# Two moves in a program order written out by hand: embedding gathers ahead of GpSimd's addition, and a small product ahead of VectorE's two large ones

## The chip, the core and the metric

The kernel runs on one core of one Trainium2 chip. The core has a matrix engine (TensorE, in the profile PE, with its weight loads PEld), VectorE (DVE), ScalarE (ACT), GpSimd (POOL) and a queue that issues transfers (SyncE, SP). Each engine runs its own list of instructions in order, and engines wait for one another through semaphores. The metric is the device time of one execution in microseconds (us).

## The reference, cut to what matters

For each of 512 samples, 40 embedding rows of 32 numbers are looked up; two layers of an attentive cross network follow, and then a small MLP.

```python
e = stack([tbl_f[ids[:, f]] for f in range(40)])        # (512, 40, 32)
res = e
for wq, wk, wv, cw in layers:                           # two layers, 200 outputs each
    phi = einsum('bfk,bgk->bkfg', e * wk, res * wq)     # per sample and k: fields f by g
    alpha = softmax(phi, over f)
    x = alpha * (e * wv)                                # scaled by the value of field f
    res = einsum('bkc,cj->bjk', x as (b, k, f*g), cw)
    outs.append(res)
z = concat(outs, axis=1).sum(over k)                    # (512, 400)
y = relu(relu([z, dense] @ W1 + b1) @ W2 + b2) @ W3
```

In the first layer g runs over the 40 fields, in the second over the 200 outputs of the first.

## The kernel before

**Tiles and turns.** Four samples by 32 values of k fill the 128 partitions; such a group is a "quad", and there are 128 quads. The main loop has one turn for each quad t, and a turn works on several quads at different stages. For quad t+4, GpSimd makes the first layer's scores (`make_phi0`, L423) and VectorE takes a bound off them (`shift0`, L592). For t+3 ScalarE takes the exps (`exp_0`, L721), VectorE sums them and takes the reciprocal (`sum_0`, L509, `rec_0`), and GpSimd scales them twice (`scale_x0`, L413 and L416). For t+2 TensorE transposes that block (`turn_x0`, L818), ScalarE copies it to SBUF, and TensorE contracts it with cw0 in two groups (`out0_of`, L891); VectorE multiplies the result by wq (`make_c`, L546, tile c1). The product c1 goes to DRAM and comes back in another layout (`store_c`, `load_u` on SP, L281 and L288) as input of the second layer. ScalarE copies the same result (`keep_out0`, L687) once c1 is made, and TensorE adds it up over k at the head of its next turn (`z0_of`, L808).

For quad t the second layer's scores are made in five parts of fields: TensorE (`phi_of`, L866) fills one PSUM tile, ScalarE takes its exps (`exp_1`, L681), and so on five times. GpSimd adds the exps of parts 0 and 1 (`add_pair`, L408, tile pair), so that TensorE has one pass fewer in the sums over f (`sums_of`, L847). For t-1 VectorE takes the reciprocal of the sums (`rec_1`, L523), TensorE spreads it to PSUM for two of the four samples (`spread_rec`, L902), and for the other two it goes by SP through DRAM (`store_rec`, `load_rec`, L268 and L275) and ScalarE copies it to PSUM (`copy_rec`, L695). VectorE multiplies the exps by it in four products (`norm`, L538, 128x2000 each); products 0 and 1 stand right behind `rec_1`, products 2 and 3 behind `make_w` (L562). TensorE sums the products by samples (`xsum_of`, L914 and L919).

**Gathers.** The 40 tables are gathered 128 samples (a chunk) at a time. The first chunk is gathered ahead of the loop. Each later chunk is gathered within 20 turns of the loop, two fields in a turn (`fetch_some`, indirect transfers on GpSimd's queue, L371): an even turn (u=0) gathers fields 0 and 1 of a group of four into `stage`, an odd turn (u=1) fields 2 and 3. At the end of ScalarE's odd turn, `major_some` waits for the four and copies them into two layouts (L644, L645). The next even turn's gather waits on GpSimd for those copies, since it writes `stage` again. There are three such stretches of 20 turns (turns 2 to 21, 34 to 53, 66 to 85), so 30 groups and 60 turns with gathers; after each stretch `prepare` transposes the new chunk (L802, L650). SP's queue stores the new chunk's rows to DRAM (`store_rows`) one turn later.

**Blocks of the second layer.** From turn 34 on each turn also does one step of the second layer's contraction for an earlier chunk (`turn_step`, `contract`, `add_z1`), called a step.

Of the kernel before, what the change touches and what calls it, by code (L numbers as in the profile page):

```python
# [34 lines left out]
def counts(n):  # L35

    return not isinstance(n, int) or n > 0


def live(t):  # L40

    return not isinstance(t, int) or 0 <= t < QUADS
# [6 lines left out]
def step_of(t):  # L49

    return not isinstance(t, int) or 0 <= t - LAG < XB * (CHUNKS - 1)
# [29 lines left out]
def cin_tower(nc, ids, tables, dense, wa, wq1, wd, cw0, cw1, w1, b1, w2, b2, w3, consts, x_scratch, out):  # L81
    with ExitStack() as ctx:
# [286 lines left out]
        def _(pool):  # L369
            def fetch(c, f, dst, done):  # L370
                pool.indirect_dma_start(out=dst, out_offset=None, in_=tables[f],  # L371
                                        in_offset=bass.IndirectOffsetOnAxis(ap=idx[:, c, f:f + 1], axis=0)
                                        ).then_inc(done, 16)
# [7 lines left out]
            def make_abc(t, u):  # L381
                pool.wait_ge(s["er_loaded"], t * 16 + 16)
                if counts(t - 1):
                    pool.wait_ge(s["x0_made"], t - 1)
                pool.tensor_tensor(abc[:, u, 0, :], er[:], w_row[:, 0, :], ALU.mult)
                pool.tensor_tensor(abc[:, u, 1:3, :], er[:].unsqueeze(1).to_broadcast([P, 2, F]),
                                   w_row[:, 2:4, :], ALU.mult).then_inc(s["abc_made"], 1)

            def make_as(t, u):
                pool.wait_ge(s["ea_loaded"], t * 16 + 16)  # L390
                if counts(t - 1):
                    pool.wait_ge(s["w_made"], t * KH - KH)
                pool.tensor_tensor(a_s[:, u, :], ea[:], ws[:].rearrange("p h f -> p (h f)"), ALU.mult).then_inc(s["as_made"], 1)

            def make_vsel(t, u):
                if counts(t - 1):
                    pool.wait_ge(s["x_summed"], t - 1)
                n = KH * Q
                dst = vsel[:, u, :].rearrange("p (b x) -> p b x", b=NB)[:, :, 0:n * K].rearrange(
                    "p b (n c) -> p b n c", c=K)[:, :, :, 0:K:NB]  # L400
                pool.tensor_tensor(dst, e_f[:, bass.ds(t * NB, NB), :].unsqueeze(3).to_broadcast([P, NB, n, F8]),
                                   wm[:].unsqueeze(1).to_broadcast([P, NB, n, F8]), ALU.mult).then_inc(s["vsel_made"], 1)

            def add_pair(t, u):
                pool.wait_ge(s["exp_made"], t * 5 + 2)
                if counts(t):
                    pool.wait_ge(s["sums_made"], t)
                pool.tensor_tensor(pair[:], ex[:, u, :, 0, :], ex[:, u, :, 1, :], ALU.add).then_inc(s["pair_made"], 1)  # L408

            def scale_x0(t, u):  # L410
                v = x0[:, u, :].rearrange("p (g f) -> p g f", f=F)
                pool.wait_ge(s["rec0_made"], t + 1)
                pool.tensor_tensor(v, v, rec0[:].unsqueeze(2).to_broadcast([P, F, F]),  # L413
                                   ALU.mult).then_inc(s["x0_scaled"], 1)
                pool.wait_ge(s["x0_scaled"], t + 1)
                pool.tensor_tensor(v, v, abc[:, u, 2, :].unsqueeze(1).to_broadcast([P, F, F]),  # L416
                                   ALU.mult).then_inc(s["x0_made"], 1)

            def make_phi0(t, u):
                if counts(t - 1):  # L420
                    pool.wait_ge(s["x0_turned"], t * 4 - 4)
                pool.wait_ge(s["abc_made"], t + 1)
                pool.tensor_tensor(x0[:, u, :].rearrange("p (g f) -> p g f", f=F),  # L423
                                   abc[:, u, 1, :].unsqueeze(2).to_broadcast([P, F, F]),
                                   abc[:, u, 0, :].unsqueeze(1).to_broadcast([P, F, F]),
                                   ALU.mult).then_inc(s["phi0_made"], 1)

            def fetch_some(t, u, chunk, i):

                done = EKF1 * (chunk - 1) + i  # L430
                if u == 0 and done:
                    pool.wait_ge(s["ekf_kept"], EKF0 + done)
                    pool.wait_ge(s["e2_kept"], EKF0 + done)
                for f in range(u * FETCH // 2, (u + 1) * FETCH // 2):
                    fetch(chunk, i * FETCH + f, stage[:, f, :], s["fetched"])

            def turn(t, u, fetched, chunk):
                if live(t + 4):
                    make_abc(t + 4, u)
                    make_phi0(t + 4, u)  # L440
                if live(t + 2):
                    make_as(t + 2, u)
                if live(t):
                    make_vsel(t, u)
                    add_pair(t, u)
                if live(t + 3):
                    scale_x0(t + 3, 1 - u)
                if fetched is not None:
                    fetch_some(t, u, *fetched)
                if isinstance(t, int) and 124 <= t < QUADS:  # L450
                    load_early(t)

            def load_early(t):

                if t == 124:
                    pool.wait_ge(s["rows_stored"], 32 * CHUNKS)
                    pool.wait_ge(s["e_turned"], CHUNKS)
                    pool.wait_ge(s["cw1_turned"], 16 * 14)
                if t == 126:
                    pool.wait_ge(s["x0_turned"], 4 * QUADS)  # L460
                    pool.wait_ge(s["out0_made"], QUADS)
                for i in {124: range(0, 3), 125: range(3, 6), 126: range(6, 14), 127: range(14, EARLY)}[t]:
                    pool.dma_start(last_cw[i], cw1_b[i]).then_inc(s["early_loaded"], 16)
# [9 lines left out]

            pool.wait_ge(s["e_kept"], 1)
            run_turns(pool, turn, prepare, unrolled=True)
            load_late()


        @block.vector
        def _(dve):  # L480
# [37 lines left out]
            def rec_1(t):  # L518
                dve.wait_ge(s["sums_made"], t + 1)
                if counts(t):  # L520
                    dve.wait_ge(s["rec_spread"], t)
                    dve.wait_ge(s["rec_stored"], t * 16)
                dve.reciprocal(rec1[:], pS).then_inc(s["rec_made"], 1)  # L523
# [18 lines left out]
            def make_c(t):  # L542
                dve.wait_ge(s["out0_made"], t + 1)
                if counts(t):
                    dve.wait_ge(s["c_stored"], t * 32)
                dve.tensor_tensor(c1[:], pO[:, 0:G], wq1_row[:], ALU.mult).then_inc(s["c_made"], 1)  # L546
# [8 lines left out]
            def make_w(t, u):  # L555

                dve.wait_ge(s["amax_made"], t + 1)
                if counts(5 * (t - 1)):
                    dve.wait_ge(s["phi_made"], t * 5 - 5)
                for h in range(KH):  # L560
                    n = F * KL
                    dve.scalar_tensor_tensor(  # L562
                        out=wphi[:, u, h * n:(h + 1) * n].rearrange("p (f k) -> p f k", k=KL),
                        in0=a_s[:, u, h * F:(h + 1) * F].unsqueeze(2).to_broadcast([P, F, KL]),
                        scalar=a_max[:, h:h + 1], in1=mask.unsqueeze(1).to_broadcast([P, F, KL]),
                        op0=ALU.subtract, op1=ALU.mult).then_inc(s["w_made"], 1)
# [28 lines left out]
            def turn(t, u, fetched, chunk):  # L595
                step = chunk is not None and step_of(t)
                if live(t - 1):
                    rec_1(t - 1)
                if step:
                    add_z1(t, chunk)  # L600
                if live(t - 1):
                    norm(t - 1, 1 - u, 0)
                    norm(t - 1, 1 - u, 1)
                if live(t + 3):
                    sum_0(t + 3, 1 - u)
                    rec_0(t + 3)
                if live(t + 4):
                    ends0(t + 4, u)
                if live(t + 1):
                    max_a(t + 1, 1 - u)  # L610
                    make_w(t + 1, 1 - u)
                if live(t - 1):
                    norm(t - 1, 1 - u, 2)
                    norm(t - 1, 1 - u, 3)
                if live(t + 2):
                    make_c(t + 2)
                if live(t + 4):
                    low(t + 4, u)
                    guard0(t + 4, u)
                    shift0(t + 4, u)  # L620
# [516 lines left out]
```

## Time and profile before

| | |
|---|---|
| median of three runs | 2997.8 us (2990.28 to 3000.4) |
| profiled execution, its own time | 2985.58 us |
| its span | 2983.7 us |
| PE busy | 2649.7 us, 89% |
| DVE busy | 2191.5 us, 73% |
| POOL busy | 2039.7 us, 68% |
| ACT busy | 1691.8 us, 57% |
| granted TensorE clock, mean | 0.955 |

The busy shares are means over the span; turns with gathers, turns without and the stretches between them differ, so the rows below go by stretches. `rec_1` (L523) runs once in each turn, so the distance between two of its starts is the length of a turn.

### The profile page before, as it was taken

To read this page: it belongs to the slowest core of one execution; us is meant where nothing else is said; L and a number is where in the kernel's file an instruction comes from. 1 tells how busy PE (TensorE), PEld (TensorE's weight loads), DVE (VectorE), ACT (ScalarE), POOL (GpSimd) and SP (SyncE) were. 2 spreads that over 40 slices of the span, in tenths; PEclk is the share of its full clock that TensorE was granted. 3 is DMA by queue.
4 is the path that set the end of the run, shared out by engine and by line. 5 is a ranking of instruction groups with operands and counts; after the bars stand their busy time and mean duration, and the time that the engine had idled before them with its cause. 6 is when DMAs were issued, how large, how long until landed. Compare 5 with 4: busy or idle time off the path is not lost.

```text
span 2983.7 us, 103244 instructions
## 1 busy us (share of the span) xinstructions
PE 2649.7 (89%) x42248; PEld 2114.8 (71%) x42248; DVE 2191.5 (73%) x2178; ACT 1691.8 (57%) x2240; POOL 2039.7 (68%) x1220
## 2 busy tenths in 40 slices
PE   0759889889999889889999989888999999999998
PEld 0647667767777777767777777777777777777766
DVE  1447777768887777777888777776888888888862
ACT  1435555556665555555666655555666666666651
POOL 6747776767777767666777677676777777777740
PEclk9979898899999999999999999998999999999999
DMA  3141111112122222222222222221222222222243
GB/s 86 31 119 52 44 51 47 49 55 57 51 65 62 60 65 62 57 63 72 72 69 69 59 66 60 59 65 51 89 66 68 73 69 66 69 69 67 68 122 93
DMA packets 204746, 196.78 MB, mean 66 GB/s; under 512 B 52745, under 2 KB 201705, under 8 KB 204666
## 3 DMA queue, kind: packets, MB, share of 16 engines
q1 hardware_dynamic: 197114, 186.38, 22.6%
q0 software_dynamic: 7168, 9.03, 1.3%
q8 instruction: 55, 0.90, 0.1%
q10 hardware_dynamic: 384, 0.26, 0.1%
q14 instruction: 25, 0.20, 0.0%
HBM read 141.22 MB, written 61.77 MB: 68 GB/s over the span
## 4 chain that ended last, share of the span: by engine, by line
PE 29%; DVE 29%; issue 15%; POOL 11%; ACT 7%; DMA 6%; SPq 1%; DVEq 1%; ACTq 1%; POOLq 0%
DVE ex L538 16%; DVE sum L509 6%; PE pF L866 5%; PE pF L818 5%; POOL x L416 4%; PE pSX L914 4%; PE pSX L847 4%; DMA stage<-tbl_dram,idx 4%; POOL x L413 3%; ACT x L721 3%; DVE wphi L562 3%; PE pO L891 3%; DVE rec L523 2%; PE pR L902 2%; PE pO L879 2%
## 5 line engine op out<-in xcount | busy, mean ns | idle before, releaser
L681 ACT ACTIVATE ex<-pF 128x1600 f32<-128x1600 f32 x640 | 964.7, 1507 | 743.5 <-PE pF L866 743.2
L538 DVE TENSOR_TENSOR ex<-ex,pR 128x2000 f32<-128x2000 f32 x512 | 1123.3, 2233 | 177.7 <-PE pR L902 128.4
L408 POOL TENSOR_TENSOR pair<-ex 128x1600 f32<-128x1600 f32 x128 | 460.1, 3594 | 547.0 <-ACT ex L681 547.0
L866 PE MATMUL pF<-xphi,wphi 32*128 32x200 f32 x10240 | 652.4, 368 | 146.7 <-ACT xqT L675 65.7
L891 PE MATMUL pO<-cw_sb,x0T 124*128 124x200 f32 (+1 forms) x3328 | 650.1, 347 | 1.3 <-ACT x0T L668 1.3
L866 PEld LDWEIGHTS pF<-xphi,wphi 32*128 32x128 f32 x10240 | 446.1, 193 | 286.0 <-issue 126.6
L891 PEld LDWEIGHTS pO<-cw_sb,x0T 124*128 124x128 f32 (+1 forms) x3328 | 571.8, 195 | 65.0 <-issue 62.9
L423 POOL TENSOR_TENSOR x<-abc 128x1600 f32<-128x1600 f32 x128 | 368.3, 2878 | 164.8 <-PE pF L818 158.1
L416 POOL TENSOR_TENSOR x<-x,abc 128x1600 f32<-128x1600 f32 x128 | 463.8, 3623 | 10.0
L914 PE MATMUL pSX<-ex,vsel 128*32 128x200 f32 x8192 | 446.5, 336 | 0.0
L523 DVE RECIPROCAL rec<-pSX 128x200 f32<-128x200 f32 x128 | 180.2, 1408 | 335.0 <-PE pSX L847 335.0
L413 POOL TENSOR_TENSOR x<-x,rec 128x1600 f32<-128x1600 f32 x128 | 368.8, 2882 | 19.9 <-DVE rec L516 13.3
L847 PE MATMUL pSX<-ex,sel 128*32 128x200 f32 x6144 | 340.1, 339 | 0.0
L914 PEld LDWEIGHTS pSX<-ex,vsel 128*32 128x32 f32 x8192 | 243.2, 110 | 80.7 <-issue 7.5
L509 DVE TENSOR_REDUCE sum<-x 128x40 f32<-128x1600 f32 x128 | 232.0, 1813 | 25.4 <-ACT x L721 25.4
L592 DVE TENSOR_TENSOR x<-x,pR 128x1600 f32<-128x1600 f32 x128 | 233.0, 1821 | 6.7 <-POOL x L423 2.1
L818 PE MATMUL pF<-cst,x 128*124 128x128 f32 (+1 forms) x1664 | 213.6, 281 | 25.6 <-POOL x L416 25.6
L847 PEld LDWEIGHTS pSX<-ex,sel 128*32 128x32 f32 x6144 | 163.5, 110 | 93.4 <-issue 62.0
L664 ACT COPY x0T<-pF 124x512 f32<-124x512 f32 x384 | 201.1, 594 | 45.9 <-PE pF L818 45.8
L562 DVE SCALAR_TENSOR_TENSOR wphi<-a_s,a_max,pR 128x640 f32<-128x640 f32 x256 | 214.1, 878 | 16.4 <-DVE a_max L552 0.2
L818 PEld LDWEIGHTS pF<-cst,x 128*124 128x124 f32 (+1 forms) x1664 | 192.4, 147 | 26.1 <-issue 20.0
L919 PEld LDWEIGHTS pSX<-ex,vsel 128*32 128x32 f32 x8192 | 179.3, 111 | 41.8 <-issue 0.6
(102 smaller groups left out, 2398.7 us busy)
## 6 DMA issues: line engine op xcount, KB each, us to landing
rec_bc<-r_rows SPq DMA_DIRECT2D x254, 200.0 KB
c_rows<-c SPq DMA_DIRECT2D x256, 100.0 KB
u<-c_rows SPq DMA_DIRECT2D x128, 200.0 KB, 2.4
cwq<-cw_b SPq DMA_DIRECT2D x96, 195.3 KB
x_scratch<-xsum SPq DMA_DIRECT2D x126, 125.0 KB, 3.2
xq<-x_scratch SPq DMA_DIRECT2D x96, 125.0 KB
r_rows<-rec SPq DMA_DIRECT2D x127, 50.0 KB, 1.9
e_rows<-ekf SPq DMA_DIRECT2D x8, 640.0 KB, 3.9
```

Of the source, the lines that this page charges most:

```text
L408: pool.tensor_tensor(pair[:], ex[:, u, :, 0, :], ex[:, u, :, 1, :], ALU.add).then_inc(s["pair_made"], 1)
L413: pool.tensor_tensor(v, v, rec0[:].unsqueeze(2).to_broadcast([P, F, F]), ALU.mult).then_inc(s["x0_scaled"], 1)
L416: pool.tensor_tensor(v, v, abc[:, u, 2, :].unsqueeze(1).to_broadcast([P, F, F]), ALU.mult).then_inc(s["x0_made"], 1)
L423: pool.tensor_tensor(x0[:, u, :].rearrange("p (g f) -> p g f", f=F), abc[:, u, 1, :].unsqueeze(2).to_broadcast([P, F, F]), abc[:, u, 0, :] ...
L509: dve.tensor_reduce(sum0[:], x0[:, u, :].rearrange("p (g f) -> p g f", f=F), AX_X, ALU.add).then_inc(s["sum0_made"], 1)
L538: dve.tensor_tensor(ex[:, u, b, :, :], ex[:, u, b, :, :], pR[:, b % 2, 0:KH * G].unsqueeze(1).to_broadcast([P, Q, KH * G]), ALU.mult).then ...
L681: nc.scalar.activation(ex[:, u, :, r, :], pF[:, :, 0:KH * G], ACT.Exp).then_inc(s["exp_made"], 1)
L818: ins = pe.transpose(pF[0:n, ch // 4, (ch % 4) * P:(ch % 4 + 1) * P], x0[:, u, ch * ROWS0:ch * ROWS0 + n], ident)
L847: ins = pe.matmul(pS[K * b:K * b + K, :], sel[:, h, :], src, start=(r == 2 and h == 0), stop=(r == Q - 1 and h == KH - 1), skip_group_chec ...
L866: ins = pe.matmul(pF[:, b, h * G:(h + 1) * G], wphi[K * b:K * b + K, u, n:n + P], xphi[K * b:K * b + K, u, h * G:(h + 1) * G], start=True, ...
L891: ins = pe.matmul(pO[:, 0:G], x0T[0:n, ch, :], cw0_sb[0:n, ch, :], start=(ch == 0), stop=(ch == NCH - 1))
L914: pe.matmul(pX[K * c:K * c + K, 0:G], w[:, h * Q + c, :], ex[:, u, b, c, h * G:(h + 1) * G], start=False, stop=False, skip_group_check=True)
```

## The change

GpSimd's turn: `fetch_some` stood behind `scale_x0`, as the last work of the turn; it now stands behind `make_vsel` and in front of `add_pair`. VectorE's turn: `make_c(t + 2)` stood behind products 2 and 3; it now stands in front of them, behind `make_w`. No instruction is added, removed or changed in size, and no semaphore's meaning changes.

```diff
@@ gpsimd, turn
                 if live(t):
                     make_vsel(t, u)
+                if fetched is not None:
+                    fetch_some(t, u, *fetched)
+                if live(t):
                     add_pair(t, u)
                 if live(t + 3):
                     scale_x0(t + 3, 1 - u)
-                if fetched is not None:
-                    fetch_some(t, u, *fetched)
@@ vector, turn
                     make_w(t + 1, 1 - u)
+                if live(t + 2):
+                    make_c(t + 2)
                 if live(t - 1):
                     norm(t - 1, 1 - u, 2)
                     norm(t - 1, 1 - u, 3)
-                if live(t + 2):
-                    make_c(t + 2)
```

## Rows read from the trace of the kernel before

**Rows 1.** The page: busy time by engine; the chain that ended last, by engine.

```profile
PE 2649.7 (89%) x42248; PEld 2114.8 (71%) x42248; DVE 2191.5 (73%) x2178; ACT 1691.8 (57%) x2240; POOL 2039.7 (68%) x1220
...
PE 29%; DVE 29%; issue 15%; POOL 11%; ACT 7%; DMA 6%; SPq 1%; DVEq 1%; ACTq 1%; POOLq 0%
```

**Rows 2.** Stretches from one start of L523 to another: length, busy times, clock.

```profile
core 0: us, PE busy (x) PEld busy (x) DVE busy (x) ACT busy (x) POOL busy (x), PEclk, DMA share, GB/s
258.79:607.96 349.17, 308.12 (x4849) 248.84 (x4853) 251.83 (x240) 195.54 (x261) 248.03 (x151) 0.90 0.18 47
607.96:641.29 33.33, 23.98 (x341) 18.99 (x341) 16.71 (x16) 15.89 (x19) 17.64 (x12) 0.80 0.14 39
682.88:842.48 159.60, 149.75 (x2592) 118.87 (x2588) 133.74 (x129) 101.35 (x128) 116.86 (x65) 1.00 0.20 53
923.00:1317.74 394.74, 353.29 (x5597) 283.69 (x5601) 290.35 (x290) 227.82 (x313) 281.11 (x171) 0.94 0.22 61
1317.74:1351.41 33.67, 25.00 (x347) 20.10 (x347) 17.07 (x17) 16.26 (x20) 18.36 (x12) 0.80 0.18 49
1638.78:2033.94 395.16, 355.56 (x5597) 286.12 (x5601) 290.46 (x289) 227.79 (x313) 281.44 (x171) 0.94 0.22 61
2332.25:2655.45 323.20, 315.41 (x5268) 252.22 (x5268) 273.25 (x273) 207.01 (x272) 233.90 (x129) 1.00 0.25 69
```

**Rows 3.** Waits over the span: us in total, times, longest us.

```profile
ACT ekf L644 <- DMA stage<-tbl_dram,idx: 140.1, 29, 5.1
...
PEld pO L808 <- ACT out L687: 68.8, 109, 1.1
PEld pO L891 <- issue: 62.9, 252, 0.5
...
ACT pR L695 <- DMA rec_bc<-r_rows: 46.1, 8, 31.7
```

**Rows 4.** Timeline of a turn without gathers: start, us, engine, line, [idle before].

```profile
1523.00 3.60 POOL L408 TENSOR_TENSOR pair<-ex 128x1600 f32<-128x1600 f32 x1 [3.51 <-ACT ex L681]
...
1524.24 2.30 PE L891 MATMUL pO<-cw_sb,x0T 124*128 124x200 f32 x12
...
1528.58 4.38 DVE L538 TENSOR_TENSOR ex<-ex,pR 128x2000 f32<-128x2000 f32 x2
...
1529.60 3.63 POOL L416 TENSOR_TENSOR x<-x,abc 128x1600 f32<-128x1600 f32 x1
...
1530.90 1.51 ACT L681 ACTIVATE ex<-pF 128x1600 f32<-128x1600 f32 x1 [1.51 <-PE pF L866]
...
1531.98 0.64 PEld L914 LDWEIGHTS pSX<-ex,vsel 128*32 128x32 f32 x16
...
1532.65 0.39 PEld L919 LDWEIGHTS pSX<-ex,vsel 128*32 128x32 f32 x16
...
1532.88 0.36 DVE L546 TENSOR_TENSOR c<-pO,wq_row 128x200 f32<-128x200 f32 x1
...
1533.65 0.43 PEld L808 LDWEIGHTS pO<-cst,out 128*100 128x100 f32 x4 [0.61 <-ACT out L687]
...
1533.94 1.46 PEld L818 LDWEIGHTS pF<-cst,x 128*124 128x124 f32 x13
```

**Rows 5.** Timeline at the end of an odd turn with gathers.

```profile
1103.90 0.98 POOL L371 DMA_INDIRECT stage<-tbl_dram,idx  x1
...
1105.19 0.94 POOL L371 DMA_INDIRECT stage<-tbl_dram,idx  x1 [0.30 <-issue]
...
1108.89 0.41 ACT L644 COPY ekf<-stage 128x128 f32 x1 [4.78 <-DMA stage<-tbl_dram,idx]
...
1111.68 1.72 PE L866 MATMUL pF<-xphi,wphi 32*128 32x200 f32 x16 [3.63 <-ACT xqT L675]
```

**Rows 6.** Waits of SP's queue over the span.

```profile
SPq L288 <- DMA c_rows<-c: 366.4, 121, 3.9
```

**Rows 7.** Timeline of the turn after SP stored the rows of a chunk.

```profile
1384.82 0.50 ACT L695 COPY pR<-rec_bc 128x400 f32<-128x400 f32 x1 [4.95 <-DMA rec_bc<-r_rows]
```

## The prediction, made before the changed kernel was run

> **What bounds the kernel now.** I began with the page. TensorE is busy for 89% of the span, and the chain that ended last is shared by TensorE, VectorE and GpSimd, with 6% of transfers in it [rows 1]. An average like that hides unlike turns, so I cut the span at the starts of L523, one per turn. Sixteen turns late in the loop, with a step and without gathers, take 323.20 us, 20.20 each; eight turns without step or gathers take 159.60, 19.95 each; the granted clock is 1.00 in both [rows 2]. Where gathers run, 15, 17 and 17 turns take 349.17, 394.74 and 395.16 us, at a clock of 0.90 to 0.94, and the turn in which a chunk is prepared takes 33 to 34 [rows 2]. The turn counts can be checked on GpSimd's column: eight instructions in a plain turn (129 for 16 turns), ten with gathers.
>
> So there are two losses to look at. The first stands at the end of each odd turn with gathers: ScalarE waits for the gathered rows, 140.1 us in 29 waits, the longest 5.1 [rows 3]. The reader sees in rows 5 why: the gathers start when GpSimd's turn is done, the second at 1105.19, and ScalarE, whose turn ends at the same time, gets the rows at 1108.89. All that ScalarE owes TensorE is then late; TensorE stands idle for 3.63 us, its next score group runs 1.72 us, and the stretch's granted clock is under 1.
>
> The second loss is small and in nearly every turn. TensorE's first work of a turn (L808) needs ScalarE's copy, which needs VectorE's product c, which stands behind products 2 and 3. In the plain turn TensorE's last load ends at 1532.65 + 0.39 = 1533.04, c runs from 1532.88 to 1533.24, and L808 starts at 1533.65 after 0.61 us of idle [rows 4]. Over the span this is 68.8 us in 109 waits, 0.63 each [rows 3]. In the plain stretch with steps TensorE is busy for 315.41 of 323.20 us [rows 2], so all its idle time is 0.49 us a turn, and this wait is most of it: nothing but TensorE's own work sets those turns otherwise, and what is taken off here shortens them.
>
> **Part one, the gathers.** Nothing is removed; two issues move from the end of GpSimd's turn to the place where it waits for ScalarE's second exps. That idle stretch is 3.51 us, from 1519.49 to 1523.00 [rows 4]. The price of two gathers goes by spacing: 1103.90 to 1105.19 is 1.29, plus 0.94 for the second, 2.23 us [rows 5]. So 1.28 us of the cover is left, and `add_pair` starts when it did. If the cover were gone, `add_pair` and both scalings would be late by up to 2.23 us in each of 60 turns.
>
> Two waits move along with them. In even turns GpSimd now waits in front of `add_pair` for ScalarE's two copies out of `stage`; ScalarE makes these before its next turn's exps, and `add_pair` waits for the second of those exps anyway, so nothing new is queued behind it. And the rows: the second gather now starts at about 1519.49 + 1.29 = 1520.78, and by the distance in rows 5 (1105.19 to 1108.89, 3.70 us) it lands by 1524.5. ScalarE asks for it after its last exps, 1530.90 + 1.51 = 1532.41, and one more copy [rows 4]. About 8 us are left, so the wait goes whole. Behind it, the first of the two copies takes 0.41 us [rows 5], both at most 0.8; TensorE is then still busy with L808 (its loads alone 0.43 us [rows 4]), so I cost them at nothing (if that cover fails, 30 times 0.8, or 24 us).
>
> What the wait costs on the path is read from the stretches: 349.17 - 15 x 19.95 = 49.9; 394.74 - 17 x 20.20 = 51.3; 395.16 - 17 x 20.20 = 51.8; together 153 us for 26 of the stalls, 5.9 each, a little over the wait itself since TensorE restarts slowly. Three more stalls stand ahead of the preparing of a chunk, where TensorE idles for other reasons too; there I count the wait alone, 3 x 4.83 = 14.5 us (from zero, if something else is late there, to 3 x 5.9 = 18). The sum of part one is 167 us.
>
> The gathers also go out beside other transfers: the reciprocal's round trip through DRAM. What they add there is not in the trace. Below, zero. Above, the nearest row is SP's wait for c's store, which at present goes out beside the gathers: 366.4 us in 121 waits is 3.03, and the longest of all is 3.9, so neighbours cost at most 0.9 us [rows 6]. I take zero, since that mean already has turns with gathers and without in it, and keep 0.9 x 60 = 54 us as the bound.
>
> **Part two, c.** `make_c` needs L891, whose last group ends at 1524.24 + 2.30 = 1526.54; VectorE comes to it at 1528.58, 2 us later, so it does not wait [rows 4]. It puts products 2 and 3 back by 0.36 us. Product 2 then ends at about 1528.58 + 0.36 + 2.19 = 1531.13, and TensorE asks for it at 1531.98: 0.85 us to spare. Product 3 is asked for only in TensorE's next turn, behind L818. So the delay costs nothing. ScalarE's copy, of c's size, can now follow its last exps at 1532.41 and, if it takes as long as c does, is done by 1532.8, before TensorE's last load ends at 1533.04. The wait of 0.63 goes.
>
> What is late next? TensorE needs some time to pass from one kind of work to another. Where it passes to L891 with all inputs ready, 62.9 us in 252 gaps shows 0.25 us, the longest 0.5 [rows 3]. I take 0.25, since this too is a passage to other tile sizes, and get 0.63 - 0.25 = 0.38 us, times 109 is 41 us; bounds 109 x 0.13 = 14 and 69. A second limit is close: L818 loads at 1533.94, and its block is ready when GpSimd's L416 ends, 1529.60 + 3.63 = 1533.23 [rows 4]. The gain of a turn cannot pass 0.71, nor the 0.49 of TensorE's idle time in turns with a step; 0.38 stays under both.
>
> With c early, SP's store of c and the load behind it also run some 4.4 us earlier, the length of the two products. Those stand in SP's queue ahead of `store_rows`, which after each chunk delays the reciprocal's round trip: one wait of 4.95 [rows 7], and 46.1 - 31.7 = 14.4 us in seven waits [rows 3]. I take half, 7 us, between zero and 14.
>
> **The sum.** 153 + 14.5 + 41 + 7 = 215 us off the profiled execution's 2985.58 gives 2770. That execution lies 12 us under the median of the runs shown. Part of what lets runs differ should sit in the landing of the gathers, which is no longer waited for, so I add 3 and not 12: 2773 us.
>
> **Rivals.** *Part two gives nothing, part one all* (0.13): another input of TensorE takes c's place, most likely GpSimd's block, which has only 0.71 us in hand. Then 2985.6 - 167 = 2818.
>
> *GpSimd cannot issue while VectorE multiplies* (0.04). At their new place the gathers fall on products 0 and 1. If they had to wait for both, 4.38 us, GpSimd would go on 3.6 us late or so; less the 0.33 us that L416 still has in hand, 60 turns would lose some 196 us, and the time would be 2966. Against it: both issues in rows 5 ran beside VectorE's work and took 0.98 and 0.94. The Trainium skill, "SBUF — State Buffer", section "Who interferes with whom", warns that transfers issued from GpSimd starve while VectorE holds the port that the two share, and says that an instruction with at most one SBUF input outside the two-port modes does not hold it. The products read the exps from SBUF and the reciprocal from PSUM, so by that rule the rival fails; no run before the change shows the two together.
>
> *The other side: the gathers hold up the reciprocal's round trip* (0.03). If they stood in its way as `store_rows` does, each of 60 turns would lose up to the 4.95 us of rows 7, 297 us, against 215 won: 3068. It turns the sign from 3.6 us a turn on. Against it: the bound of 0.9 us above.
>
> *The wait for the rows stays* (0.03): should the rows land as late as ScalarE asks whatever the start, only part two is left, 2985.6 - 48 = 2938. The 8 us in hand speak against it.
>
> **How the numbers follow.** The forecast has the remaining 0.77. Its own range is 2735 (no passing gap, all of the 14 us, a shorter preparing) to 2805 (the long gap, no help at the row stores, some of the copies seen). The first rival adds up to 2818, and runs may lie some us above the profile; 2735 to 2825 leaves out the last three rivals and a little of each end. About 0.3%, 9 us, is what can be told from no change. Faster 0.95, same 0.02, slower 0.03.
>
> **What would show it.** Right: no wait of L644 for stage after the first groups; turns with gathers as long as the others, clock 1.00 there; L408's idle about 1.3 us in turns with gathers; the wait of L808 for ScalarE gone, turns near 19.8 with a step and 19.6 without; the preparing turn near 28.5. Wrong: L408 starting after the exps' end in turns with gathers; L818 now waiting for L416; L695 waiting for its transfer in turns with gathers; product 2 waited for by L914.

## The result, and the profile after

The changed kernel takes 2739.57 us (median of four runs, 2739.36 to 2744.12) against 2994.04 us for the kernel before in the same comparison: a ratio of 0.9154, 95% interval 0.9129 to 0.9179. The forecast was 2773 us, within 2735 to 2825. The profiled execution takes 2739.76 us with a span of 2737.9 us, 245.8 us less than before. These are the page's lines of busy time and of the chain, which answer to [rows 1]:

```profile
PE 2569.7 (94%) x42248; PEld 2050.9 (75%) x42248; DVE 2189.3 (80%) x2178; ACT 1677.0 (61%) x2240; POOL 2040.9 (75%) x1220
...
PE 88%; POOL 3%; DMA 3%; DVE 3%; issue 1%; SPq 1%; ACT 1%; DVEq 0%; ACTq 0%; POOLq 0%
```

The chain was shared by TensorE, VectorE and GpSimd; now 88% of it is TensorE's. The same stretches as in [rows 2], cut at the starts of L524, `rec_1` in the changed file:

```profile
core 0: us, PE busy (x) PEld busy (x) DVE busy (x) ACT busy (x) POOL busy (x), PEclk, DMA share, GB/s
255.29:546.62 291.33, 279.61 (x4849) 222.72 (x4845) 250.70 (x240) 192.15 (x254) 247.97 (x151) 1.00 0.23 56
546.62:571.91 25.29, 21.73 (x341) 17.55 (x341) 16.71 (x16) 15.70 (x19) 16.55 (x11) 0.93 0.17 44
610.76:766.16 155.40, 149.18 (x2592) 118.83 (x2588) 133.71 (x128) 100.43 (x128) 116.96 (x65) 1.00 0.21 55
844.52:1178.41 333.89, 333.89 (x5597) 267.92 (x5593) 290.28 (x290) 222.41 (x305) 281.21 (x171) 1.00 0.28 72
1178.41:1205.39 26.98, 24.15 (x347) 19.32 (x347) 17.07 (x17) 16.10 (x20) 17.95 (x13) 0.87 0.20 53
1480.39:1815.80 335.41, 334.05 (x5597) 267.99 (x5593) 290.28 (x290) 222.40 (x305) 281.09 (x171) 1.00 0.28 72
2097.07:2411.36 314.29, 314.29 (x5268) 252.24 (x5268) 273.20 (x273) 205.22 (x272) 233.78 (x129) 1.00 0.26 71
```

Turns with gathers are as long as the others now: 333.89 / 17 = 19.64 us, as 314.29 / 16 = 19.64 in the plain stretch; without a step 291.33 / 15 = 19.42 and 155.40 / 8 = 19.43. The granted clock is 1.00 in all of these. By the page's count TensorE is busy through the whole of the plain stretch with steps; `less_tensor` below shows that this count can hide a short wait.

The odd turn with gathers shows where the first loss went (timeline of the changed kernel):

```profile
984.05 0.98 POOL L371 DMA_INDIRECT stage<-tbl_dram,idx  x1
...
984.50 4.38 DVE L539 TENSOR_TENSOR ex<-ex,pR 128x2000 f32<-128x2000 f32 x2 [0.53 <-PE pR L903]
...
985.34 0.94 POOL L371 DMA_INDIRECT stage<-tbl_dram,idx  x1 [0.30 <-issue]
...
987.44 3.60 POOL L408 TENSOR_TENSOR pair<-ex 128x1600 f32<-128x1600 f32 x1 [1.16 <-ACT ex L682]
...
996.94 0.44 ACT L645 COPY ekf<-stage 128x128 f32 x1
...
997.26 0.33 ACT L646 COPY e<-stage 128x128 f32 x1
...
997.54 0.43 PEld L809 LDWEIGHTS pO<-cst,out 128*100 128x100 f32 x4
...
998.19 0.17 ACT L657 COPY z0T<-pO 100x8 f32 x1 [0.59 <-PE pO L809]
```

The two issues lie in the idle time in front of `add_pair`, of which 1.16 us is left. The second gather starts 11.6 us before ScalarE copies its rows, and the copy now has no wait in front of it, where [rows 5] shows one of 4.78. The copies end before TensorE's L809 has given ScalarE its next work.

The plain turn shows the second (to be held against [rows 4]):

```profile
1373.56 0.36 DVE L547 TENSOR_TENSOR c<-pO,wq_row 128x200 f32<-128x200 f32 x1
...
1373.83 4.37 DVE L539 TENSOR_TENSOR ex<-ex,pR 128x2000 f32<-128x2000 f32 x2
...
1374.58 3.63 POOL L416 TENSOR_TENSOR x<-x,abc 128x1600 f32<-128x1600 f32 x1
...
1377.28 0.32 ACT L688 COPY out<-pO 128x200 f32<-128x200 f32 x1
...
1377.63 0.39 PEld L920 LDWEIGHTS pSX<-ex,vsel 128*32 128x32 f32 x16
...
1378.09 0.43 PEld L809 LDWEIGHTS pO<-cst,out 128*100 128x100 f32 x4
...
1378.38 1.45 PEld L819 LDWEIGHTS pF<-cst,x 128*124 128x124 f32 x13
```

c is made ahead of the products, ScalarE's copy is done at 1377.60, and L809 starts 0.07 us after TensorE's last load (1377.63 + 0.39 = 1378.02), where 0.61 us lay before. GpSimd's block is ready at 1374.58 + 3.63 = 1378.21 and L819 takes it at 1378.38, 0.17 us later where 0.71 lay before, so GpSimd is now close behind TensorE. Of the waits over the span, these three lines are what is left: ScalarE's wait for rows, the wait for GpSimd that could have come in place of c's, and the wait that c caused:

```profile
ACT ekf L645 <- DMA ex<-tbl_dram,idx: 49.1, 4, 18.6
...
PE pF L819 <- POOL x L416: 28.9, 4, 19.8
...
PEld pO L809 <- ACT out L688: 3.9, 3, 2.0
```

The four waits of L645 are those for the first chunk, ahead of the loop; the 29 waits for `stage`, 140.1 us in [rows 3], are gone.

**Where the time came from.** From the first start of `rec_1` to the last, the 127 turns took 247.0 us less. The turns that waited for rows give 49.9 + 51.3 + 50.2 = 151.4 us (each stretch's gain, less the 0.53 or 0.56 us a turn of the plain ones); the three preparing turns 23.2 - 1.7 = 21.5; plain shortening 34 x 0.53 + 93 x 0.56 = 70; the turns behind the row stores 7.5. Small things make the rest: the last three turns, which drain the loop, take 3.8 us longer than before.

### The profile page after: what moved, and what is told of

Same layout as the page of the kernel before. It is cut to its first block, busy times and chain, and to the rows that moved or that the text cites. A ratio compares the mean times of both kernels' runs of the same rounds, so it can differ in the third digit from the quotient of the medians.

```text
span 2737.9 us, 103244 instructions
## 1 busy us (share of the span) xinstructions
PE 2569.7 (94%) x42248; PEld 2050.9 (75%) x42248; DVE 2189.3 (80%) x2178; ACT 1677.0 (61%) x2240; POOL 2040.9 (75%) x1220
## 4 chain that ended last, share of the span: by engine, by line
PE 88%; POOL 3%; DMA 3%; DVE 3%; issue 1%; SPq 1%; ACT 1%; DVEq 0%; ACTq 0%; POOLq 0%
PE pO L892 21%; PE pF L867 19%; PE pSX L848 13%; PE pSX L915 13%; PE pF L819 7%; PE pR L903 4%; PE pSX L920 3%; PE pO L880 3%; PE pO L809 2%; DVE rec L524 2%; POOL ex L371 1%; PE pO L1055 1%; PE pF L832 1%; POOL x L416 1%; POOL x L413 1%
## 5 line engine op out<-in xcount | busy, mean ns | idle before, releaser
L867 PE MATMUL pF<-xphi,wphi 32*128 32x200 f32 x10240 | 617.3, 355 | 37.4 <-ACT ex L682 36.5
L892 PE MATMUL pO<-cw_sb,x0T 124*128 124x200 f32 (+1 forms) x3328 | 632.0, 341 | 1.3 <-ACT x0T L669 1.3
L892 PEld LDWEIGHTS pO<-cw_sb,x0T 124*128 124x128 f32 (+1 forms) x3328 | 553.7, 190 | 62.4 <-issue 60.3
L867 PEld LDWEIGHTS pF<-xphi,wphi 32*128 32x128 f32 x10240 | 419.0, 185 | 177.2 <-issue 101.8
L416 POOL TENSOR_TENSOR x<-x,abc 128x1600 f32<-128x1600 f32 x128 | 464.3, 3627 | 10.0
L915 PE MATMUL pSX<-ex,vsel 128*32 128x200 f32 x8192 | 445.5, 336 | 0.0
L524 DVE RECIPROCAL rec<-pSX 128x200 f32<-128x200 f32 x128 | 180.2, 1408 | 242.5 <-PE pSX L848 242.5
L915 PEld LDWEIGHTS pSX<-ex,vsel 128*32 128x32 f32 x8192 | 242.9, 110 | 80.1 <-issue 7.4
L819 PE MATMUL pF<-cst,x 128*124 128x128 f32 (+1 forms) x1664 | 214.8, 282 | 28.9 <-POOL x L416 28.9
L819 PEld LDWEIGHTS pF<-cst,x 128*124 128x124 f32 (+1 forms) x1664 | 192.6, 147 | 29.6 <-issue 21.6
```

Source lines behind the costliest of these rows:

```text
L819: ins = pe.transpose(pF[0:n, ch // 4, (ch % 4) * P:(ch % 4 + 1) * P], x0[:, u, ch * ROWS0:ch * ROWS0 + n], ident)
L867: ins = pe.matmul(pF[:, b, h * G:(h + 1) * G], wphi[K * b:K * b + K, u, n:n + P], xphi[K * b:K * b + K, u, h * G:(h + 1) * G], start=True, ...
L892: ins = pe.matmul(pO[:, 0:G], x0T[0:n, ch, :], cw0_sb[0:n, ch, :], start=(ch == 0), stop=(ch == NCH - 1))
L915: pe.matmul(pX[K * c:K * c + K, 0:G], w[:, h * Q + c, :], ex[:, u, b, c, h * G:(h + 1) * G], start=False, stop=False, skip_group_check=True)
```

## The experiments

Ratios are to the kernel before, times are medians; the changed kernel is the one measured at 2739.57 us.

**One part alone.**

```diff
 # gathers_alone: the kernel before, with only GpSimd's turn changed
                     make_vsel(t, u)
+                if fetched is not None:
+                    fetch_some(t, u, *fetched)
+                if live(t):
                     add_pair(t, u)
                 if live(t + 3):
                     scale_x0(t + 3, 1 - u)
-                if fetched is not None:
-                    fetch_some(t, u, *fetched)
```

> Only the gathers move; c stays behind VectorE's products 2 and 3. If the two parts act apart from each other, the stretches with gathers give back what they gave with both parts, 153 us, and the three preparing turns 21 us, both without the 0.55 us a turn that plain turns won: 2994 - 174 = about 2820 us; plain turns stay at 20.20 and 19.95 us, and the wait of L808 for ScalarE's copy stays at 0.6 us a turn. If ScalarE's copies out of stage are hidden only because c is early, each odd turn with gathers pays some 0.6 us: 30 x 0.6 = 18 us more, about 2838 us, and those turns are longer than the even ones.

Measured: 2819.95 us, ratio 0.9422 (0.9393 to 0.9451). Its stretches with gathers (15 and 17 turns) and the plain one:

```profile
257.93:557.08 299.15, 280.66 (x4849) 222.88 (x4845) 250.75 (x240) 193.66 (x254) 247.95 (x151) 1.00 0.21 55
866.55:1209.85 343.30, 335.07 (x5597) 268.08 (x5593) 290.32 (x289) 224.43 (x305) 281.10 (x171) 1.00 0.26 70
...
2159.86:2483.06 323.20, 315.42 (x5268) 252.43 (x5268) 273.26 (x273) 207.04 (x272) 233.84 (x129) 1.00 0.25 69
```

343.30 / 17 is 20.19, the length of a plain turn of the kernel before, and the plain stretch is 323.20 as in [rows 2]. So the move of the gathers removes the wait whole, by itself, and the copies out of `stage` need no help from c. The turns behind the row stores stay as they were (69.1 us for the three, 68.5 before).

```diff
 # c_alone: the kernel before, with only VectorE's turn changed
+                if live(t + 2):
+                    make_c(t + 2)
                 if live(t - 1):
                     norm(t - 1, 1 - u, 2)
                     norm(t - 1, 1 - u, 3)
-                if live(t + 2):
-                    make_c(t + 2)
```

> Only c moves; the gathers stay at the end of GpSimd's turn. If the parts act apart, every one of the 127 turns wins 0.55 us and the row stores 7 us: 2994 - 77 = about 2917 us. If the gain of c is lost wherever ScalarE waits for the rows (the rows land by GpSimd's clock, so ScalarE only comes to that wait sooner), the 30 odd turns with gathers win nothing: 97 x 0.55 + 7 = 60 us, about 2934 us, and the mean wait of ScalarE for the rows grows from 4.8 to 5.4 us.

Measured: 2914.9 us, ratio 0.9736 (0.9704 to 0.9768). The sum fits the first theory, but not turn by turn. These are its stretches with gathers and the plain one:

```profile
255.05:591.50 336.45, 301.26 (x4849) 243.75 (x4853) 252.17 (x240) 194.76 (x261) 248.66 (x151) 0.92 0.19 49
895.66:1291.66 396.00, 368.73 (x5597) 298.65 (x5601) 291.28 (x290) 226.12 (x313) 282.14 (x171) 0.90 0.22 61
1598.30:1984.55 386.25, 359.86 (x5597) 290.67 (x5601) 290.71 (x289) 226.06 (x313) 282.23 (x171) 0.92 0.23 63
2271.48:2585.76 314.28, 314.28 (x5268) 252.40 (x5268) 273.27 (x272) 205.22 (x272) 233.78 (x129) 1.00 0.26 71
```

The plain stretch has the full gain, 314.28 us. A stalled turn costs (336.45 - 15 x 19.43) / 8 = 5.6 us over a plain one in the first stretch, where it cost 6.2, but (396.00 - 17 x 19.64) / 9 = 6.9 in the second, where it cost 5.7: that stretch is longer than in the kernel before. In the third it costs 5.8, as before. The second theory's wait of 5.4 us did not come either, since the rows land sooner. First the waits over the span (131.8 / 29 = 4.5 us each), then the second gather and ScalarE's copy in one odd turn of this kernel:

```profile
ACT ekf L644 <- DMA stage<-tbl_dram,idx: 131.8, 29, 5.2
```
```profile
1077.70 0.94 POOL L371 DMA_INDIRECT stage<-tbl_dram,idx  x1 [0.30 <-issue]
...
1080.16 0.41 ACT L644 COPY ekf<-stage 128x128 f32 x1 [4.55 <-DMA stage<-tbl_dram,idx]
```

ScalarE has the rows 2.46 us after the second gather starts, against 3.70 in [rows 5]. In the kernel before, c's store to DRAM is issued at the very time of the gathers; here it has been issued some 4 us earlier. That this is why the rows land 1.2 us sooner is an inference; no run separates it. What the stalls cost also goes with the granted clock: 0.92, 0.90 and 0.92 in the three stretches here, 0.90, 0.94 and 0.94 before. So the sum of the two parts alone (174 + 79 = 253 us) meets the 254 us of both partly by luck: with both, no stalled turn is left for c to act on.

**Is it the earlier start, or the idle time in front of the addition?**

```diff
 # gathers_behind_addition: the changed kernel, gathers one place later
                 if live(t):
                     make_vsel(t, u)
+                if live(t):
+                    add_pair(t, u)
                 if fetched is not None:
                     fetch_some(t, u, *fetched)
-                if live(t):
-                    add_pair(t, u)
                 if live(t + 3):
```

> The changed kernel, but the gathers stand between GpSimd's addition and its two scalings: still some 7 us sooner than before the change, no longer under GpSimd's idle time. If what counts is that the issue lies under the idle time in front of the addition (GpSimd has about 0.1 us in hand behind it), each of 60 turns is 2.1 to 2.3 us longer: 2740 + 132 = about 2870 us, TensorE's L819 waits for L416, and ScalarE still never waits for the rows. If only the earlier landing counts, 2740 us.

Measured: 2932.09 us, ratio 0.9792 (0.9761 to 0.9822): 192 us slower than the changed kernel, more than either number. ScalarE no longer waits for `stage` at all, so the earlier start alone would have been enough for that wait. But the issue now lies on GpSimd's path, and TensorE waits for its block (waits over the span; then from the timeline GpSimd's block and TensorE's load and transposes behind it, with the transposes of the next turn; then the two turns as stretches):

```profile
PE pF L819 <- POOL x L416: 145.6, 59, 19.8
```
```profile
921.34 3.59 POOL L416 TENSOR_TENSOR x<-x,abc 128x1600 f32<-128x1600 f32 x1
...
925.05 1.39 PEld L819 LDWEIGHTS pF<-cst,x 128*124 128x124 f32 x13 [2.13 <-issue]
925.06 1.63 PE L819 MATMUL pF<-cst,x 128*124 128x128 f32 x13 [2.05 <-POOL x L416]
...
946.87 2.78 PE L819 MATMUL pF<-cst,x 128*124 128x128 f32 x13 [2.05 <-POOL x L416]
```
```profile
906.94:928.74 21.80, 19.75 (x333) 15.76 (x329) 17.07 (x18) 12.83 (x17) 15.04 (x9) 1.00 0.25 65
928.74:952.26 23.52, 21.47 (x337) 17.25 (x337) 17.08 (x18) 13.66 (x19) 17.06 (x11) 0.93 0.23 60
```

The same idle time of 2.05 us costs 2.2 us in one turn (21.80 against 19.60 in the same turn of the changed kernel) and 3.8 in the next (23.52 against 19.69): after it the transposes ran 1.63 us in the one and 2.78 in the other, and the granted clock over the turn was 1.00 or 0.93. The first is the price that was expected, the second has a slower TensorE on top. So the early start without the cover is not enough. The kernel before shows the other half: in its stretches with gathers `add_pair` still waited for ScalarE by 2.8 us or more behind the issues in all turns but one, so the issues were covered, but they came too late. Both things are needed.

**How much cover is left?**

```diff
 # gathers_twice: the changed kernel, every gather issued again into a spare tile (fetch_some;
 # the spare tile and its semaphore are left out here)
                     fetch(chunk, i * FETCH + f, stage[:, f, :], s["fetched"])
+                if 2 * done + u:
+                    pool.wait_ge(s["refetched"], 32 * (2 * done + u))
+                for f in range(u * FETCH // 2, (u + 1) * FETCH // 2):
+                    fetch(chunk, i * FETCH + f, spare[:, f, :], s["refetched"])
```

> The changed kernel, but each turn with gathers issues its two gathers a second time, into a spare tile that nobody reads: 4 x 1.29 - 0.35 = 4.8 us of issue in a place with 3.5 us of idle time. If the cover is what the idle time in front of the addition says, 1.2 us of it stick out, and each of 60 turns is 1.1 us longer: 2740 + 66 = about 2806 us. If GpSimd is not what the turn waits for, or the transfers themselves set the time, it is 2740 us, or well above 2806 with ScalarE waiting for the reciprocal's transfer (L696).

Measured: 2798.86 us, ratio 0.9348 (0.9318 to 0.9378), 59 us slower than the changed kernel. Its stretches with gathers:

```profile
259.22:570.62 311.40, 282.01 (x4849) 223.84 (x4845) 250.74 (x241) 192.28 (x254) 275.59 (x181) 1.00 0.22 54
869.13:1222.15 353.02, 336.59 (x5597) 269.20 (x5593) 290.33 (x289) 222.61 (x305) 312.48 (x205) 1.00 0.27 70
```

353.02 / 17 = 20.77 is 1.13 us over the 19.64 of the changed kernel, and 311.40 / 15 = 20.76 is 1.34 over 19.42. With and without a step a turn takes the same time: GpSimd sets it now, and TensorE's waits for its block (L824 for L417 in this file) are 82.8 us in 59 turns, where the changed kernel has 28.9 in 4. The 60 turns lose 1.1 to 1.3 us each, as the idle time in front of the addition says, and doubled transfers do nothing beyond it. The clock stays at 1.00 here, so each turn pays only what it waits.

**Must c be in front of both products?**

```diff
 # c_between: the changed kernel
-                if live(t + 2):
-                    make_c(t + 2)
                 if live(t - 1):
                     norm(t - 1, 1 - u, 2)
+                if live(t + 2):
+                    make_c(t + 2)
+                if live(t - 1):
                     norm(t - 1, 1 - u, 3)
```

> The changed kernel, but c stands between products 2 and 3 and not in front of both. If c has only to be ready when ScalarE has done its last exps, the time is that of the changed kernel, 2740 us within 0.3%, plain turns 19.6 to 19.7 us. If the earlier trip of c through DRAM has a part in the gain (the row stores), a few us are lost: 2743 to 2747 us, in the turns behind the row stores.

Measured: 2741.18 us (2738.08 to 2750.91), ratio 0.9158 (0.913 to 0.9186): no difference that can be told. Its plain stretch:

```profile
2095.68:2409.98 314.30, 314.30 (x5268) 252.24 (x5268) 273.28 (x273) 205.52 (x272) 233.81 (x129) 1.00 0.26 71
```

c only has to be ready when ScalarE ends its last exps. The three turns behind the row stores take 62.0 us against 59.3, so the earlier trip through DRAM is worth 2.7 us there, in the turns that the second theory named. The time of the whole does not show it: the three preparing turns take 73.0 us here and 77.8 in the changed kernel, at granted clocks of 0.93, 1.00 and 1.00 against 0.93, 0.87 and 0.93.

**What would a shorter TensorE bring?**

```diff
 # less_tensor: the changed kernel (xsum_of)
-                for h in range(KH):
+                for h in range(KH if b != 2 else 0):
                     for c in range(NB):
                         g0 = h * G + part * c
```

> The changed kernel without the last eight small products (128x50) of the third sample's sums in each turn, so that fields 32 to 39 of that sample are missing from its x: 0.39 us less for TensorE, right in front of L809. If TensorE alone sets the turn now, 126 x 0.39 = 49 us are won: 2691 us. If GpSimd's block (L416) is next, 0.1 us behind, only some 13 us are won: about 2727 us, and L819 waits for L416.

Measured: 2723.27 us, ratio 0.9097 (0.9066 to 0.9129), 16 us faster. The number is near the second theory's, and its reason shows, though not as a listed wait (timeline of a plain turn, then 16 plain turns with a step):

```profile
2115.54 3.63 POOL L416 TENSOR_TENSOR x<-x,abc 128x1600 f32<-128x1600 f32 x1
...
2118.08 0.86 PE L915 MATMUL pSX<-ex,vsel 128*32 128x200 f32 x16
...
2118.87 0.43 PEld L809 LDWEIGHTS pO<-cst,out 128*100 128x100 f32 x4 [0.32 <-ACT out L688]
...
2119.29 1.40 PEld L819 LDWEIGHTS pF<-cst,x 128*124 128x124 f32 x13
```
```profile
2083.85:2396.81 312.96, 312.96 (x5012) 248.05 (x5012) 273.27 (x272) 205.22 (x272) 233.78 (x129) 1.00 0.26 71
```

GpSimd's block is ready at 2115.54 + 3.63 = 2119.17, and L819 starts 0.12 us later. That is the distance at the end of a true wait for this block: in `gathers_behind_addition`, L416 ends at 921.34 + 3.59 = 924.93 and L819 starts at 925.05. In `less_tensor` it is 0.12 or 0.13 us in every turn of the stretches cut above, in the changed kernel 0.12 to 0.19. L819 also starts later behind L809, by 0.42 us (2118.87 to 2119.29) where the changed kernel has 0.29 (1378.09 to 1378.38). So GpSimd's block holds TensorE in each of these turns, and the second theory is right. No wait is listed, as L809's loads last until 2119.30.

TensorE became shorter by less than the loads' 0.39 us. L809 starts 0.31 us after ScalarE's copy (1378.09 - 1377.60 = 0.49 in the changed kernel), so 0.18 was saved there, and most of it is lost again at L819. A plain turn with a step gains 0.08 us (312.96 against 314.29 for 16), one without 0.12. Between the two profiled executions the turns differ by 18.5 us in all: 10.8 in the turns of these kinds, 5.0 in the last three, 2.0 in the preparing ones. The page counts TensorE as busy for the whole stretch although it is held.

**A faster version.** In the stretches of the changed kernel one turn stands out, 48.35 us at the issue of 14 large transfers that turn the second layer's weights round (first line); they hold SP's queue, and with it the reciprocal's round trip.

```diff
 # weights_spread: the changed kernel (SP's queue); turn_cw1 now returns the 14
 # pairs of addresses and issues nothing (its own lines are left out here)
             def turn(t, u, chunk=None, move=None):
                 ...
                     load_rec(t - 1)
+                if move:
+                    sp.dma_start(*move).then_inc(s["cw1_turned"], 16)
 ...
             for t in range(-5, 3):
                 turn(t, t % 2)
-            turn_cw1()
 ...
-            loop(3, 22, None)
+            for t, move in enumerate(turn_cw1(), 3):
+                turn(t, t % 2, move=move)
+            loop(17, 22, None)
```

> The changed kernel, but the 14 transfers that turn the second layer's weights round in DRAM, issued in one go behind turn 2 (one turn of 48.4 us there), are issued one a turn in turns 3 to 16, behind the reciprocal's loads. If that turn is long only since SP's queue is held, 25 to 29 us are won: 2711 to 2715 us. If the transfers hold up the loads behind them wherever they stand, the stretch gives it back in turns above 19.4 us: 2740 us.

Measured: 2707.37 us, ratio 0.9036 (0.9005 to 0.9068), 32 us faster than the changed kernel. The turn and the 14 turns behind it, of the changed kernel and then of this one:

```profile
168.10:216.45 48.35, 20.70 (x331) 15.89 (x331) 16.90 (x17) 13.07 (x18) 16.55 (x11) 0.72 0.53 149
216.45:488.39 271.94, 261.04 (x4530) 207.94 (x4526) 233.98 (x224) 179.58 (x238) 231.55 (x141) 1.00 0.23 56
```
```profile
168.64:188.11 19.47, 18.74 (x331) 14.96 (x331) 16.71 (x17) 13.09 (x18) 16.61 (x11) 1.00 0.49 130
188.11:460.06 271.95, 261.06 (x4530) 208.18 (x4526) 234.02 (x225) 179.59 (x238) 231.49 (x141) 1.00 0.29 75
```

48.35 becomes 19.47, and the 14 turns in which the transfers now go out are as long as before: one at a time they are hidden. ScalarE's longest wait for the reciprocal falls from 28.5 us to 1.8.

## Why the prediction was right, step by step

The mechanism of both parts came as told, but the two terms that were off, c and the preparing turns, were both too small: the measured 2739.57 us lies only 5 us above the low end of the range, and it lies inside because that end had been worked out with no passing gap for c and all of the help at the row stores.

- **The wait for the rows** goes whole. Forecast 153 us for 26 stalls, measured 151.4. The cover was put at 1.28 us after the move, measured 1.15 to 1.24 in turns with a step and 0.94 to 1.03 in those without (0.02 in the one turn in which the issue was held, told at the end), and `gathers_twice` shows that it is real. The 8 us of margin in landing were 7.1 to 7.7.
- **The three preparing turns** were under-sized: 14.5 us forecast, 21.5 measured. I counted ScalarE's wait alone. But the wait also left TensorE idle for 6 us, and the transposes behind it (L802) took 2.37 us, now 1.28 (L803). The first such turn, before and after:

```profile
629.52 2.37 PE L802 MATMUL pF<-cst,e 128*128 128x128 f32 x10 [5.93 <-ACT e L645]
```
```profile
562.39 1.28 PE L803 MATMUL pF<-cst,e 128*128 128x128 f32 x10
```

  A few us of the 21.5 are chance: a preparing turn of the kernels with both moves takes 23.6 to 27.1 us, at granted clocks of 1.00 to 0.87.
- **c** was the term that was mis-sized: 41 us forecast, 70 measured. What was wrong is the residual gap of 0.25 us, taken from another passage; it is 0.07. I also multiplied by the 109 turns in which the wait showed, where nearly all 127 gained. The bound of 69 us, from a gap of zero, was the better value. The gain of a turn also stood a little over the 0.49 us that I gave as a limit from TensorE's busy time in turns with a step: it is 0.56, that is the 0.49 of idle time and 0.07 of time that counted as busy (315.41 against 314.29 us for 16 turns), probably since the ends of products in the profile are modelled and hide a part of the idle time. The other limit, 0.71 from GpSimd's block, had left out the 0.12 us from that block's end to L819's start; it is 0.59, and c's gain came within 0.03 of it.
- **The row stores** gave 7.5 us, forecast 7. That was half of a bound with no reason for the half, so the hit is luck. `gathers_alone` and `c_alone` show that they belong to c.
- **The 3 us** added for the distance of the profiled execution from the median came to nothing: 2739.76 and 2739.57.
- **Costs at nothing** held: product 2 late by c's 0.36 us is not waited for (the list of waits has none of L915 for VectorE), and ScalarE's copies out of `stage` are hidden with c early or late.
- **The rivals.** GpSimd's issue is not held by VectorE's products: at 984.05 and 985.34 the two gathers take 0.98 and 0.94 us, 1.29 apart, as in [rows 5], with products 0 and 1 running from 984.50 to 988.88. The Trainium skill, "SBUF — State Buffer", section "Who interferes with whom", lets a VectorE instruction with one SBUF input pass GpSimd by; the trace agrees, with these numbers. The gathers do not hold up the reciprocal's round trip: ScalarE's waits for it are 7 in the changed kernel and 4 in `gathers_twice`, against 8 before. GpSimd's block did not take c's place, but by little: `less_tensor` shows that it sets the turn once TensorE is 0.1 us shorter.
- **A price that was too low**, though it decided nothing: for the case without cover I gave up to 2.23 us a turn. `gathers_behind_addition` pays 192 / 60 = 3.2 us, as TensorE runs slower after some of the waits (and that held turn pays 7.0).

## What to carry to other kernels

In a program order written by hand, look at what each engine waits for and put work that needs nothing new into that wait; the room is the idle time of that place, and it can be read to a tenth of a microsecond. A late input costs more than its wait if TensorE's clock falls behind it, and less if the engine is waited for by nobody, so price a stall by the length of whole turns and not by the wait. A producer has only to be as early as the last of its consumer's other inputs: c gained the same in front of one large product as in front of two. An engine that the profile shows busy through a whole stretch can still be held: compare the start behind a suspected input with the distance that a known wait for it ends with.

## What the runs showed of the hardware that was not expected

The same 2.05 us of idle time on TensorE was followed by transposes of 1.63 us in one turn and of 2.78 us in another, at granted clocks of 1.00 and 0.93 over the turn. ScalarE had the rows 3.70 us after the second gather's start before and 2.46 with c alone moved, in the turns shown. In one turn of the changed kernel GpSimd's issue of a gather was held for 3.2 us where 0.30 is usual, and that turn took 21.11 us. A turn of 21.0 to 21.2 us stands at the same place in `gathers_alone`, `c_between`, `less_tensor` and `weights_spread`; in `gathers_behind_addition` the hold is 5.3 us and the turn 28.11; in `gathers_twice` there is none. What holds it there is open.
